# Decoder with routed experts: earlier weight loads, spread record stores and two reordered operations at the experts' start and end

### Which function is being tuned?

```python
x = x + attn(_layernorm(x), ...)          # local windows + global memory, gated
x = x + xattn(_layernorm(x), ctx_1024, ctx_1024, mask, Wq, Wk, Wv, Wo)
xf = _layernorm(x).reshape(-1, D)
probs = softmax(xf @ router_w.T)
top_p, top_i = top_k(probs, 2)
top_p = top_p / sum(top_p)
cw = sum(top_p[..., None] * one_hot(top_i, 8), axis=1)
for e in range(8):
    h = silu(xf @ w1[e].T) * (xf @ w3[e].T)
    out = out + cw[:, e:e + 1] * (h @ w2[e].T)
x = x + out
```

### Which lines change?

Six edits. SyncE issues the weight loads of ranks 1 and 2 right behind that of rank 0, in the last row but one, no longer behind those for tiles 1 and 2. In the rows, GpSimd's third record store comes behind the splitting of the queries and the fourth waits for the row's second `values`. Ahead of the experts, the first gathers and the record stores of the tenth row alternate, each store held until a given step of the last row. TensorE turns tile 1 ahead of tile 0's first layer, and ScalarE copies it ahead of tile 0's SiLU. At the last tile VectorE scales tile 69 ahead of the gate multiply of tile 70.

```diff
--- before.py
+++ after.py
@@ -1486,12 +1486,12 @@
             if b == NB - 2:
                 sp.wait_ge(ordered, 1)
                 load_rank(0)
+                load_rank(1)
+                load_rank(2)
         sp.wait_ge(listed, 2)
         sp.wait_ge(scored, UPR * (NB - 1))
         load_first(1)
         load_first(2)
-        load_rank(1)
-        load_rank(2)
         store_x(NB - 2)
         sp.wait_ge(scored, UPR * NB)
         load_rank(3)
@@ -1628,18 +1628,30 @@
             if b < NB - 3:
                 deviations(b + 3)
             if routed:
-                dispatch(b - 6, (1, 2))
+                dispatch(b - 6, (1,))
             if b < NB - 2:
                 split_row(b + 2)
                 make_zero(b + 2)
             if b == 2:
                 set_tables()
             if routed:
+                dispatch(b - 6, (2,))
+                pool.wait_ge(valued, UPR * b + 2)
                 dispatch(b - 6, (3,))
         row_deviations(NB - 3)
-        for r in range(4):
-            gather(r)
-        dispatch(NB - 7)
+        r = NB - 1
+        gather(0)
+        gather(1)
+        pool.wait_ge(scored, UPR * NB)
+        dispatch(NB - 7, (0,))
+        gather(2)
+        pool.wait_ge(turned, UPR * r + 2)
+        dispatch(NB - 7, (1,))
+        gather(3)
+        pool.wait_ge(turned, UPR * r + 3)
+        dispatch(NB - 7, (2,))
+        pool.wait_ge(turned, UPR * NB)
+        dispatch(NB - 7, (3,))
         row_deviations(NB - 2)
         dispatch(NB - 6)
         for n in range(N_ST + 1):
@@ -1952,10 +1964,10 @@
         values(r, 3)
         turn_x(0)
         project(r, 0)
+        turn_x(1)
         hidden(0)
         pe.wait_ge(proj_read, NT * r + 1)
         turn_back(r, 1)
-        turn_x(1)
         hidden(1)
         turn_att(r, 1)
         turn_x(2)
@@ -2135,8 +2147,8 @@
         copy_attT(r, 0)
         copy_out(r, 3)
         copy_xT(0)
+        copy_xT(1)
         activate(0)
-        copy_xT(1)
         activate(1)
         copy_attT(r, 1)
         apply_row_norm(NB - 2)
@@ -2457,9 +2469,11 @@
         row_statistics(r)
         scale(0)
         for n in range(2, N_ST + 1):
-            if n < N_ST:
+            if n < N_ST - 1:
                 multiply(n)
             scale(n - 1)
+            if n == N_ST - 1:
+                multiply(n)
             if n == 4:
                 copy_counts(BATCHES - 2)
                 place(BATCHES - 2)
```

### What did one profiled run look like?

One profiled execution on the slowest core, in us unless ns is written; L12 is line 12 of the kernel. 1 busy time (PEld: TensorE's weight loads), 2 busy tenths in 40 slices (PEclk: granted clock), 3 DMA queues, 4 the chain that ended last, 5 costly groups with the idle time before them and its releaser, 6 DMA issues.

```text
span 1146.1 us, 28482 instructions
## 1 busy us (share of the span) xinstructions
PE 1073.4 (94%) x11049; PEld 920.9 (80%) x11049; DVE 673.9 (59%) x1341; ACT 647.9 (57%) x870; POOL 545.7 (48%) x646
## 2 busy tenths in 40 slices
PE   7899999999999987999998998999999999999995
PEld 6777777787777765777776776799999999999994
DVE  4488888889878875788886878422424222222221
ACT  2466666666565654777776765554545444554441
POOL 5534455353553322433655553557754444444442
PEclk9899999999999997999998999999999999999998
DMA  8673553645436232656665654975432223322221
GB/s 213 168 180 109 146 152 91 175 112 155 130 81 186 73 99 48 177 169 173 137 162 143 147 127 134 249 198 56 48 54 47 47 47 49 51 49 47 47 44 22
DMA packets 174563, 130.23 MB, mean 114 GB/s; under 512 B 60810, under 2 KB 162927, under 8 KB 174432
## 3 DMA queue, kind: packets, MB, share of 16 engines
q1 hardware_dynamic: 155280, 106.79, 35.8%
q0 software_dynamic: 15840, 18.77, 11.0%
q10 hardware_dynamic: 3312, 2.85, 0.9%
HBM read 88.29 MB, written 40.08 MB: 112 GB/s over the span
## 4 chain that ended last, share of the span: by engine, by line
PE 49%; DMA 6%; DVE 2%; issue 2%; ACT 1%; SPq 1%; POOLq 0%; ACTq 0%; DVEq 0%
PE ps_scores L1849 21%; PE ps_out L1867 10%; PE ps_turn L1712 4%; DMA weights<-in_w3T 2%; DMA weights<-q_scr 2%; PE ps_misc L1744 2%; PE ps_scores L1699 2%; PE ps_out L1724 2%; PE ps_misc L1665 2%; PE ps_turn L1828 1%; PE ps_misc L1732 1%; PE ps_scores L1692 1%; DMA q_scr<-qp 1%; PE ps_scores L1773 1%; PE ps_turn L1754 1%
## 5 line engine op out<-in xcount | busy, mean ns | idle before, releaser
L1849 PEld LDWEIGHTS ps_scores<-xgT,weights 128*128 128x128 f32 x2272 | 264.0, 192 | 5.4 <-ACT xgT L2068 2.0
L1849 PE MATMUL ps_scores<-xgT,weights 128*128 128x128 f32 x2272 | 265.9, 275 | 1.3 <-ACT xgT L2068 1.3
L2355 DVE TENSOR_TENSOR gate<-ps_scores,silu 128x512 f32<-128x512 f32 x71 | 49.1, 692 | 247.0 <-ACT silu L2084 247.0
L915 ACT ACTIVATE weights<-ps_scores 128x1024 f32<-128x1024 f32 x128 | 126.9, 1024 | 81.3 <-PE ps_scores L608 65.7
L2084 ACT ACTIVATE silu<-ps_scores 128x512 f32<-128x512 f32 x71 | 42.4, 597 | 202.2 <-PE ps_scores L1849 202.1
L1867 PE MATMUL ps_out<-w2s,gate 128*128 x560 | 132.6, 380 | 0.8 <-DVE y L2361 0.8
L2077 ACT COPY weights<-weights 128x2048 f32 x68 | 129.9, 1910 | 5.7 <-DMA weights<-in_w3T 5.1
L1867 PEld LDWEIGHTS ps_out<-w2s,gate 128*128 128x128 f32 x560 | 100.9, 190 | 12.0 <-issue 1.2
L1081 DVE TENSOR_REDUCE sa_rowmax<-ps_turn 128x8 bf16<-128x1024 f32 x64 | 77.8, 1215 | 34.4 <-PE ps_turn L585 34.3
L920 ACT CAST weights<-ps_scores 8x1024 bf16<-8x1024 f32 x64 | 64.3, 1005 | 53.8 <-PE ps_scores L599 53.8
L2036 ACT ACTIVATE weights<-ps_scores 128x960 f32<-128x960 f32 x63 | 61.4, 974 | 38.8 <-PE ps_scores L1699 38.3
(11 more groups left out here) (294 smaller groups left out, 2103.2 us busy)
## 6 DMA issues: line engine op xcount, KB each, us to landing
weights<-w_scr SPq DMA_DIRECT2D x60, 256.0 KB, 4.1
weights<-q_scr SPq DMA_DIRECT2D x96, 128.0 KB
ks<-w_scr SPq DMA_DIRECT2D x24, 256.0 KB, 3.6
weights<-k_scr SPq DMA_DIRECT2D x48, 120.0 KB, 3.1
w_scr<-wp SPq DMA_DIRECT2D x7, 768.0 KB, 3.6
q_scr<-qp SPq DMA_DIRECT2D x14, 384.0 KB
weights<-in_w1T SPq DMA_DIRECT2D x10, 512.0 KB, 7.8
weights<-in_w3T SPq DMA_DIRECT2D x10, 512.0 KB, 12.2
```

The lines of the kernel that those rows point to most:

```text
L915: act.activation(probs[s % 2][:], m.scores[s % 2][:], ACT.Exp, scale=SCALE).then_inc(exped, 1)
L1849: mm = pe.matmul(h_ps[r % 2][:, j, c, :], weights[:, j, k, c * P:(c + 1) * P], xgT[r % 2][:, k, :], start=(k == 0), stop=(k == DT - 1))
```

### How long did it take before?

| | |
|---|---|
| median of 3 runs | 1139.58 us (1139.28 to 1142.28) |
| profiled execution, its own time | 1147.94 us |
| span in the profile | 1146.1 us |
| mean granted TensorE clock | 0.981 |
| TensorE busy | 1073.4 us (94%) |
| VectorE busy | 673.9 us (59%) |
| ScalarE busy | 647.9 us (57%) |
| GpSimd busy | 545.7 us (48%) |

### Faster or slower?

The kernel needs nearly the same time, 0.45% less.

With the change the kernel takes 1135.99 us (median of 16 runs, 1132.50 to 1142.15); the kernel before, timed again beside it on the same chips, takes 1141.54 us (16 runs, 1136.58 to 1152.73). The ratio is 0.9955, 95% interval 0.9934 to 0.9977: 5.1 us faster, between 2.6 and 7.5 us. The profiled execution took 1136.64 us with a span of 1134.8 us, where the profiled one of before had a span of 1146.1 us. The two spans differ by 11.3 us, more than twice the measured gain, so part of the difference of the two traces is not the change.

The account below looks back on a forecast made before the run. TensorE was taken as the bound, with the chain of output stores at the very end. Gains of 1.3 us (experts' start) and 2.1 us (end) sum to 3.4 us, perhaps 0.2 more: 1136.0 us, range 1133.4 to 1138.8.

Parts of the forecast that it names:

- The end: Last output stores: scaling the last but one tile ahead of the gate multiply lets the last store start earlier, 2.1 us less.
- The turning of tile 1: Experts' start: turning the second tile ahead of the first layer hides ScalarE's copy under matmuls, removing a 0.46 us wait.
- The early weight loads: Experts' start: ranks 1 and 2 loaded one row earlier let the weight copy start at 743.6, removing a 0.88 us wait.
- The record stores: Rows of cross attention: the stores only move within GpSimd's idle time, so they count zero.
- a late query load: Rows: early weight loads and held stores delay query load or normalisation, TensorE clock halves; 4 us twice gives 1144 us.

### Why was the prediction right in its sum and wrong in two of its steps?

The forecast was 1136.0 us against a median of 1139.58, that is 3.4 us faster, range 1133.4 to 1138.8. Measured were 1135.99 us and a ratio of 0.9955 (0.9934 to 0.9977), that is 5.1 us faster. That the absolute number agrees to 0.01 us is luck: the kernel before, timed 16 times, has a median of 1141.54 us and not the 1139.58 us of its first three runs, and that makes up for a gain forecast too small.

**The main cause.** The gain has two parts of similar size. Spreading GpSimd's record stores in the rows of cross-attention gave 2.3 us (that edit alone: ratio 0.998, interval 0.9967 to 0.9994). The two reorderings, at the experts' start and at the end of the span, gave 3.3 us (alone: ratio 0.9971, interval 0.9943 to 0.9998), of which the traces account for 2.7. The product of the two ratios is 0.9951, the measured one 0.9955. So nothing clear of noise is left for the early weight loads and for the alternation of the first gathers with the tenth row's record stores, which was never run alone.

**The end, right.** The forecast said that the last output store waited for the store ahead of it, whose data had been scaled only behind the last gate multiply, and that scaling first would free 2.1 us. In the trace after, the last store starts 0.77 us after its scaling starts, against 2.82 us before: 2.05 us. In every kernel with this reordering the last store waited for its data, in every kernel without it for the store ahead.

**The turning of tile 1, right.** The forecast took away the 0.46 us that tile 1's layer waited for ScalarE's copy, and allowed 0.2 us more. From the turning of tile 0 to the layer of tile 2 TensorE took 12.70 us without the early turning (724.57 to 737.27, with the record stores alone spread) and 12.06 with it (720.77 to 732.83, with the reorderings alone): 0.64 us.

**The early weight loads, wrong.** The forecast counted 0.88 us because ScalarE's copy of weights for tile 3 had waited 4.58 us for a load, and said that loading ranks 1 and 2 in the row before, where the DMA engines stood idle, would remove it. The idle stretch was real and the loads did fill it, but the wait did not come back: it cost TensorE nothing in any of five other traces of kernels whose ranks 1 and 2 were loaded in the old place. With the changed kernel's early loads alone taken back, the ratio was 0.9939 (0.9917 to 0.9962): no loss is seen, though the times alone would not exclude a gain of 1 us from the early loads. The loads even meet the experts' start a little worse: with them early, the stretch from tile 0's turning to tile 2's layer took 12.22 us (723.88 to 736.10) and not 12.06; the same in both kernels with early loads (12.22 and 12.23) and in all three with late ones and the early turning (12.06 each). In the changed kernel ScalarE gets to that copy at 735.26 us, 13.7 us after the load of the fourth rank is issued (721.60). With ranks 1 and 2 in their old place that distance was 13.5 to 14.2 us in the five other traces, and the load had landed by then in four of them and 0.77 us late in the fifth, which TensorE did not feel.

**The record stores, wrong.** The forecast read that GpSimd had idle time and set zero for moving its stores. That reasoning looked at GpSimd and not at what else goes to device memory and back at that moment: the queries of the coming rows, which SyncE stores and loads again. In the profiled execution of before TensorE waited 1.68 and 2.93 us for those queries, behind the second wait at half its clock, and the forecast did not look at these rows before it counted zero. It named a late query load only as what the change might cause. The runs show that the place of the stores matters: with them spread the kernel was 2.3 us faster. The waits for queries by trace, in us: stores as before 4.61, 2.09 and 0.72; stores spread 0, 0, 0.32 and 0.96. An earlier splitting of the queries on GpSimd can hardly be what helps: it ended only 0.15 us earlier in a row (16.32 against 16.47 us behind the row's first scores). With three stores issued back to back the kernel was 3.5 us slower (ratio 1.0031, interval 1.0010 to 1.0052) with the same number of stores and bytes, and the waits came to 4.49 us; but there the splitting also ended 1.24 us later, so that run cannot tell close stores from late splitting. The Trainium skill says in "DMA: Bandwidth & Descriptors", section "Queues, rings and completion order", that each DMA engine serves the queue rows it has work for in turns, packet by packet, which would let GpSimd's stores hold up SyncE's transfers. The gain from the spreading does not contradict that, but no run here shows the engines' turns themselves.

**Why the total still came out inside the range.** Two misses went opposite ways: 0.88 us counted for the early weight loads that they did not bring, and nothing for the spreading, which brought 2.3 us. With them put right the sum is 4.8 us (2.05 for the end, 0.48 for the start as the changed kernel has it, 12.70 against 12.22 us, and 2.3) and not 3.4.

**What the two traces show beyond this.** Their spans differ by 11.3 us. Of that, 7.4 us are the two waits of that one execution with the clock behind them (1.8 and 5.6), while the spreading is worth 2.3 us on average; 1.7 us lie in self-attention, where no instruction was changed, and where the clock stood at 0.83 in the trace of before between 395 and 405 us and at 1.00 in the other; about 1 us is the wait for weights. Reading the gain off the two profiles would have doubled it.

What stays open: whether the move of the third store or the holding of the fourth does the work, since only both together were run; and by which way a store of 128 small records makes the queries late. Where TensorE waited over 1 us, the load had been issued 10.0 to 10.9 us before TensorE needed it, held by the landing of the queries' own store, and took 11.6 to 13.2 us to land. In the three waits of 0.3 to 0.6 us with the stores spread it had been issued 12.2, 8.8 and 13.0 us before and took 12.6, 9.2 and 13.2 us. So the traces do not say whether the records held up the store of the queries or their load. The waits that the trace puts down to "issue" are waits for that load as well: in each of over 0.3 us in the rows where records are stored, SyncE's next store of queries, which waits for the same load, started 0.09 to 0.12 us ahead of the scores.

### What carries over to other kernels?

A wait that is removed on paper must be one that comes back: compare the same gap in several executions before counting it, above all where a DMA's landing ends it. And a store that costs its own engine nothing can still make a load late that the bound engine waits for: ask what is in flight when it is issued, and try spacing many small stores apart when a load on the critical path runs beside them. When an operation is moved, ask also which other operation of the same engine moves with it. At the end of a kernel, where stores are serial, put the operation that feeds the last but one store ahead of everything that only the last one needs.

### What did the runs show of the hardware?

The same code took between 1136.58 and 1152.73 us for the kernel before. One source of this is seen in the traces: a wait can cost TensorE up to about twice its length, when the matmuls behind it run at half the clock for a while (2.93 us of waiting, 5.6 us lost, and mean clocks of 0.83, 0.50 and 0.82 in three windows of 4 us). By the time from one row's first scores to the next row's, waits of 2.01, 2.09 and 2.48 us in two other kernels cost 3.7, 3.8 and 4.2 us, but one of 1.68 us cost 1.8 us and left the clock at 1.00. And a wait of 1.5 us in self-attention, the same in both traces, was followed by a mean clock of 0.83 in one and 1.00 in the other.

```profile
395.00:405.00 10.00, 8.07 (x101) 6.10 (x101) 6.62 (x11) 5.32 (x7) 2.92 (x3) 0.83 0.18 54
```

```profile
395.00:405.00 10.00, 7.80 (x130) 6.06 (x123) 7.95 (x13) 5.99 (x7) 2.92 (x3) 1.00 0.14 42
```

The first line is of the kernel before, the second of the changed one, the same window of both.
